# Clearing the query stack on VectorE and ScalarE, and loading the first tile rows earlier, in a two-layer attention and expert kernel

## What was changed

The clearing of `qst` (128 partitions, 8,192 columns of float32) leaves GpSimd: VectorE clears heads 0 to 5 ahead of its first statistics, ScalarE heads 6 to 15 with a copy of zeros ahead of its first activation. `fill_stacks` waits for both in a semaphore of its own. In both layers, at the end of pair 0, the loads of the first 8 tiles' rows (with their waits for the scatter) are issued ahead of the copies into the second half of pair 1's stacks, where they stood behind them.

```diff
@@ -56,6 +56,7 @@
 H1, KV1, DH1, DL1 = 8, 2, 128, 32
 SCALE1 = 128 ** -0.5
 CA1 = P + SEQ
+ZEROED_BY_DVE = 6
 STACK = ((0, 0), (1, 0), (0, 1))
 KROWS = len(STACK) * DL1
 STACK_LOADS = (len(STACK) * (1 + HG), 2 * len(STACK))
@@ -334,6 +335,7 @@
         s.const, s.wload, s.w1load, s.vload, s.rload = (
             sem(x) for x in ("const_loaded", "w_loaded", "w1_loaded", "vectors_loaded", "router_loaded"))
         s.xload = [sem(f"x_loaded{q}") for q in range(4)]
+        s.queries_zero = sem("queries_zeroed")
         s.zero, s.zstore, s.out = sem("zeroed"), sem("empty_stored"), sem("out_stored")
         s.lload, s.vec_ps, s.vec_sb, s.dve = sem("later_loaded"), sem("vectors_turned"), sem("vectors_sb"), sem("dve_step")
 
@@ -546,7 +548,8 @@
                         for k in range(MADE[n]):
                             store_made(n, 0, k)
                         if n == 0:
-                            sp.wait_ge(s.zero, 15)
+                            sp.wait_ge(s.zero, 14)
+                            sp.wait_ge(s.queries_zero, 2)
                         for b in range(2):
                             fill_stacks(n, 0, b)
                         load_experts(n, (4, 2)[n], (6, 4)[n])
@@ -557,6 +560,11 @@
                             elif kind == "MT":
                                 fill_max(n, it, g)
                             elif kind == "B" and g[1] == NU[n] - 1 and it < PAIRS - 1:
+                                if it == 0 and g[0] == 1:
+                                    all_scattered(sp, n)
+                                    sp.wait_ge(s.zstore, 64)
+                                    for x in plan.pop((0, 0)):
+                                        load_rows(n, *x)
                                 fill_stacks(n, it + 1, g[0])
                         if it == 0 and i - 1 in EXPERT_STEPS[n] and EXPERT_STEPS[n][i - 1] + 2 < E:
                             e = EXPERT_STEPS[n][i - 1] + 2
@@ -566,9 +574,6 @@
                         if it and i % 2:
                             for x in plan.pop((it, i // 2), []):
                                 load_rows(n, *x)
-                    if it == 0:
-                        all_scattered(sp, n)
-                        sp.wait_ge(s.zstore, 64)
                     for at in sorted(x for x in plan if x[0] == it):
                         for x in plan.pop(at):
                             load_rows(n, *x)
@@ -590,7 +595,7 @@
                         rows = ytok[n][k * TOK + q * QT:k * TOK + (q + 1) * QT, :]
                         sp.dma_start(yt[k][:, 4 * q:4 * q + 4, :], rows.rearrange("(t p) c -> p t c", p=P)).then_inc(s.yt_load[q], 16)
                 if n == 0:
-                    sp.wait_ge(s.zero, 16)
+                    sp.wait_ge(s.zero, 15)
                     load_biases(1)
             for q in range(4):
                 sp.wait_ge(s.x_out, q + 1)
@@ -613,7 +618,6 @@
             for i in range(4):
                 pool.memset(ones32[:, i, D0 * i:D0 * i + D0], 1.0).then_inc(s.zero, 1)
             pool.memset(f32(kst[:]), 1.0).then_inc(s.zero, 1)
-            pool.memset(f32(qst[:]), 0.0).then_inc(s.zero, 1)
 
             for n in range(2):
                 l = L[n]
@@ -669,6 +673,9 @@
                     else:
                         act.activation(o, x_, ACT.Copy).then_inc(s.lgt_sb, 1)
 
+            act.wait_ge(s.zero, 4)
+            act.activation(qst[:, ZEROED_BY_DVE:, :].rearrange("p h (k c) -> p (h k) c", c=P),
+                           zeros.unsqueeze(1).broadcast_to([P, 4 * (H0 - ZEROED_BY_DVE), P]), ACT.Copy).then_inc(s.queries_zero, 1)
             act.wait_ge(s.vec_ps, 1)
             act.activation(vcol[:], M[:, 0:16], ACT.Copy).then_inc(s.vec_sb, 1)
             sqrt_sd(0)
@@ -1345,6 +1352,7 @@
                     x_ = V.tensor_copy(xs[n][k][:, :, P + 1:P + 2].rearrange("p t a -> p (t a)"), rs[:, 5 + k, :])
                 x_.then_inc(s.rows, 1)
 
+            V.memset(f32(qst[:, 0:ZEROED_BY_DVE, :]), 0.0).then_inc(s.queries_zero, 1)
             row_stats(0, base3, slice(0, NT))
             norm_rows(0, base3, xn3, slice(0, NT))
             dve.wait_ge(s.zero, 13)
```

## The computation

```python
x = L0_attn_x                                   # 8 x 256 x 128, float32
xn = _layernorm(x, axis=-1)
x = x + _L0_attn_ref(xn, ...) + _L0_ffn_ref(xn, ...)   # 16 heads of 8, window 32; top 2 of 8 experts, gelu
xn = _layernorm(x, axis=-1)
x = x + _L1_attn_ref(xn, ...) + _L1_ffn_ref(xn, ...)   # 8 heads of 128 on 2 latent K/V heads, causal; top 1 of 8 experts, relu
return x
```

## Baseline

| what | us |
|---|---|
| timed runs, median (lowest to highest) | 563.26 (563.17 to 564.55) |
| the profiled execution's own time | 558.77 |
| its span | 556.6 |
| TensorE busy in the span | 459.0 (82%) |
| VectorE busy | 280.4 (50%) |
| ScalarE busy | 210.4 (38%) |
| GpSimd busy | 125.7 (23%) |
| TensorE's share of the chain that ended last | 69% |

### Its profile

One profiled execution on the slowest core, in us unless ns is written; L12 is line 12 of the kernel. 1 busy time (PEld: TensorE's weight loads), 2 busy tenths in 40 slices (PEclk: granted clock), 3 DMA queues, 4 the chain that ended last, 5 costly groups with the idle time before them and its releaser, 6 DMA issues.

```text
span 556.6 us, 11427 instructions
## 1 busy us (share of the span) xinstructions
PE 459.0 (82%) x4031; PEld 348.1 (63%) x4032; DVE 280.4 (50%) x668; ACT 210.4 (38%) x349; POOL 125.7 (23%) x133
## 2 busy tenths in 40 slices
PE   1753979689999699999899885659779979988991
PEld 1542866567867567767668664447457657766761
DVE  6757780345423245513254537776365366356354
ACT  2421004243478243478244450501414613632530
POOL 9002775002221202221202230037001120220220
PEclk9975558989999989999999997855989999999997
DMA  7996795311133301133300260395750640470005
GB/s 232 216 92 196 229 151 147 106 30 33 34 107 78 89 7 35 31 108 77 87 15 22 69 180 2 99 243 168 212 102 25 187 105 6 134 160 11 18 16 155
DMA packets 74295, 55.87 MB, mean 100 GB/s; under 512 B 15085, under 2 KB 65656, under 8 KB 74248
## 3 DMA queue, kind: packets, MB, share of 16 engines
q1 hardware_dynamic: 70728, 47.95, 36.2%
q0 software_dynamic: 3520, 7.27, 4.2%
HBM read 32.98 MB, written 21.87 MB: 99 GB/s over the span
## 4 chain that ended last, share of the span: by engine, by line
PE 69%; DVE 16%; issue 4%; DMA 4%; ACT 3%; SPq 2%; POOL 1%; DVEq 0%; ACTq 0%; POOLq 0%
PE S L804 23%; PE HB L1061 10%; PE M L804 10%; PE XY L804 9%; PE AT L1071 5%; DVE vm L1488 3%; PE HB L1064 2%; DMA ytr<-ytok 2%; PE XY L1053 1%; PE S L808 1%; DMA ytok<-tr 1%; SPq L510 1%; DVE cn L1488 1%; DVE ln L1166 1%; PE S L810 1%
## 5 line engine op out<-in xcount | busy, mean ns | idle before, releaser
L637 POOL DMA_INDIRECT ytok<-tr x62 | 59.2, 955 | 320.8 <-DVE tr L1503 317.7
L804 PE MATMUL S<-cb 128*128 128x320 bf16 (+2 forms) x448 | 111.6, 303 | 13.4 <-DVE vm L1455 4.9
L804 PE MATMUL S<-kst,qst 96*128 96x160 f32 (+2 forms) x384 | 86.2, 345 | 0.0
L1462 DVE TENSOR_REDUCE mx<-S 128x4 f32<-128x640 f32 x64 | 52.6, 824 | 43.4 <-PE S L804 43.4
L804 PEld LDWEIGHTS S<-kst,qst 96*128 96x128 f32 x384 | 67.2, 230 | 3.8
L804 PEld LDWEIGHTS S<-cb 128*128 128x128 bf16 x448 | 39.8, 105 | 47.4 <-issue 17.8
L1061 PE MATMUL HB<-wt,tr 128*128 x124 | 66.4, 618 | 1.0 <-ACT tr L742 1.0
L804 PE MATMUL XY<-wt,ah 128*128 x496 | 66.4, 277 | 0.1
L804 PE MATMUL S<-qst,kst 98*128 98x320 f32 (+1 forms) x192 | 65.7, 430 | 0.0
L804 PEld LDWEIGHTS XY<-wt,ah 128*128 128x128 f32 x496 | 60.2, 192 | 1.8 <-issue 1.4
L804 PE MATMUL M<-pt,vm 128*32 128x160 f32 (+2 forms) x768 | 47.9, 322 | 14.9 <-DVE base L1419 7.9
(11 more groups left out here) (233 smaller groups left out, 626.8 us busy)
## 6 DMA issues: line engine op xcount, KB each, us to landing
qst<-qd SPq DMA_DIRECT2D x24, 256.0 KB
wt<-in_L_ffn_W SPq DMA_DIRECT2D x16, 256.0 KB, 4.6
wt<-in_L_ffn_w SPq DMA_DIRECT2D x16, 256.0 KB, 4.4
tr<-xbuf SPq DMA_DIRECT2D x62, 65.0 KB, 2.6
kst<-kd SPq DMA_DIRECT2D x24, 128.0 KB
qst<-qd SPq DMA_DIRECT2D x96, 32.0 KB
ytr<-ytok SPq DMA_DIRECT2D x12, 256.0 KB, 4.4
xbuf<-trr SPq DMA_DIRECT2D x1, 2496.0 KB, 17.6
```

The lines of the kernel that those rows point to most:

```text
L637: pool.indirect_dma_start(ytok[n], bass.IndirectOffsetOnAxis(ap=xrow[:, k, P:P + 1].bitcast(I32), axis=0), ys[:, t % YSLOT, :], None).then ...
L804: return mm_(o, w, x, start=start, stop=stop, skip_group_check=True)
L1462: V.tensor_reduce(mx[:, b, 2 * u:2 * u + 2, :].rearrange("p x t -> p t x"), S[:, b2:b2 + 2, 0:2 * KW].rearrange("p t (x k) -> p t x k", x= ...
```

## A guess before measuring

The prediction took one long dependent chain to set the end, with both touched stretches on it. Gains of 1.9 (front), 3.9 (pairs 0 to 1) and 0.5 (layer 1) sum to 6.3 us, giving 557.0 us, range 553.5 to 561.0.

## On the chip

Change in run time: -1.0%.

| | before | changed |
|---|---|---|
| first three runs, median us | 563.26 | |
| timed side by side, 20 runs each, median us | 561.43 | 555.64 |
| ratio, 95% interval | | 0.9896 (0.9869 to 0.9923) |
| span of the profiled execution, us | 556.6 | 551.8 |
| granted TensorE clock over the span | 0.899 | 0.904 |

The change makes the kernel 1.0% faster, about 5.8 us. The sign is not in doubt. The changed kernel's median holds one slow run, which the ratio leaves out.

The account below looks back on a forecast made before the run.

Parts of the forecast that it names:

- 1.9 us from the front: Start of the kernel: the second unit of scores follows the first at about 54.8 instead of 56.67; gain 1.9 us.
- Held VectorE: Start: GpSimd's clearing holds VectorE's small operation until 13.36; without it that ends near 9.0, layer norm 3.5 us earlier.
- 3.9 us between pairs 0 and 1: Between pairs 0 and 1: rows issued before the last copies end TensorE's 4.61 us wait; attention output gains 3.9 us.
- 0.5 us in layer 1: Same place in layer 1: little wait for the rows there, so moving their loads gains 0.5 us.
- Later copies cost nothing: Stack copies behind the moved row loads: they land 2 to 3 us later, for scores that come much later.
- The way to a slower kernel: VectorE's clearing held until 6.4, statistics at 9.6 instead of 3.6, row loads delaying the stack: 565.5 us; slower 0.05.

## Review

### Why the prediction was right, and where one step was wrong

**The main cause of the gain is the earlier loads of the tile rows.** With the rows moved alone, and the stack still cleared by GpSimd, the kernel took 552.17 us against 558.57, ratio 0.9897 (0.9861 to 0.9933), as large a gain as the whole change's 0.9896 in its first set of runs. With the clearing moved alone it took 558.0, ratio 0.9983 (0.996 to 1.0006). In a second set of runs the whole change gave 0.984 (0.9808 to 0.9873), so that the clearing adds something to the rows is not excluded.

The forecast was 557.0 us, 6.3 below the 563.26 of before. The measured ratio, 0.9896, is 5.8 us on about 560. That the total came so near is in part luck: it counted 1.9 us from the front, which are not there, and fell short elsewhere.

- **Held VectorE: right.** The step said that VectorE's small operation, 4.61 us long, was held by GpSimd's clearing, and that the layer norm would move forward by 3.5 us once it went. The operation took 0.17 us in the changed kernel, and the square root started at 8.99 us in place of 13.40, 4.4 us earlier (3.6 with the clearing moved alone).
- **1.9 us from the front: this step failed.** The forecast said that the first scores, held by the stack copies, could start at about 53.4 us and the second unit, which had waited for the value rows until 56.67, at about 54.8. The failed term is the end of that second wait: the copies' issue was taken to end at 51.35 us in every run, and 2 us were allowed for their landing. In two profiles of the changed kernel the issue of these copies ended at 53.8 and 51.5 us and the scores started 3.0 and 3.3 us after that; with the clearing moved alone, 51.1 us and 3.9. The second unit came at 58.06, 56.01 and 56.30. So the front moved TensorE's wait from the value rows to the transfer of the stack (7.95, 3.62 and 3.04 us in the three), and the term was between -1.4 and +0.7 us. Even that is within what executions differ by: with the rows moved alone, and the front as it was, the second unit came at 55.19. The reason given, that SyncE's queue and not VectorE paces these copies, was the right one, taken too lightly. With four expert loads issued behind the copies in both kernels, the second unit came at 52.43 with the new clearing and at 55.34 with GpSimd's, and the medians were 549.23 and 551.0 us; the intervals of the two ratios overlap, so a worth of the clearing in that order is likely and not shown.
- **3.9 us between pairs 0 and 1: right.** The attention output now starts 2.27 us after VectorE's reciprocal, where it took 6.09: 3.8 us. Another 0.4 us comes up to the second expert tile, where TensorE is no longer slow. After its 4.61 us of standing still its granted clock was 0.50, the lower of its two levels (1.2 and 2.4 GHz), from 110 to 116 us. In the changed kernel, where it does not stand so long, it was 1.00 from 107 to 119, as in all the profiles with the rows moved, and the first expert matmuls took 1.12 us for 1.91. In all, 4.3 us.
- **0.5 us in layer 1: right in size, but not in the profile of before.** There TensorE's wait of 0.67 us for the rows was hidden behind VectorE. It cost time only where TensorE came earlier: with the clearing moved alone it stood 1.86 us, and the value copy came 2.60 us after the reciprocal in place of 2.13, 0.5 us. The changed kernel is 1.1 us shorter here than the kernel before (5.98 us for 7.12), all of it ahead of that wait. The granted clock was 0.56 from 406 to 408 us in the kernel before and 1.00 in the others, after TensorE had stood 2.34 us for VectorE; with the clearing alone it stood as long, and the clock stayed. Why it fell in one and not in the other is open; the wait for the rows came after the fall and did not cause it.
- **Later copies cost nothing: right.** The last was issued 3.7 us later, and no scores waited for them.
- **The way to a slower kernel did not occur.** VectorE's clearing was not held until 6.4 us: it ran from 1.45 to 4.07, and the statistics started at 3.98 in place of 3.58.

Of the measured 5.8 us (4.3 to 7.4 by the interval) the traces thus place 4.3 us at the start of pair 1 and 0.5 us in layer 1, and nothing certain at the front; the remaining 1 us is not placed. Open remains why the same kernel gave 0.984 (0.9808 to 0.9873) in a second set of runs on another occasion. Its profile is 3.8 us shorter than the first one's; 2.5 us of that are there by the end of pair 0, where the stack copies started at 46.20 us in place of 48.51, and 1.0 us more are added between pair 1 and layer 1, which no run took apart.

### What to carry to other kernels

Two waits can stand close behind each other on one path: when a forecast takes one away, price what is behind it by its own end, the landing included, and give the term the smaller of the two steps. When one engine issues all transfers in order, look for loads that already have what they wait for but stand behind copies that still wait and are wanted later; moving them cost nothing here, and saved the clock's fall at the start of pair 1 as well as the wait. A part of a change that measures as nothing may be worth something once the wait behind it is shorter: here the traces point that way, and the timed runs do not settle it. And compare a mark with a kernel that leaves the code ahead of it alone, before a difference of 1 or 2 us between two executions is put down to a change.

### What the runs showed that was not expected

- The table `in_c_dump`, 39 KB in rows of 8 bytes, holds the queue of transfers far longer than its size suggests: its issue took 9.0 to 9.9 us, and the next transfer's issue took another 8.4 to 10.5 us in the kernel before, the change (both profiles) and its two halves. It landed 21.9 to 24.8 us after its issue. From 26 to 36 us in the kernel before, the DMA engines were busy throughout, while what they moved fell to 7 GB/s from 32 to 34 us. That it is the rows' size that does this was only argued; no run changed it.
- The stores of keys and queries of pair 0, 512 KB each, landed 5.6 to 8.0 us after their issue in the kernel before, in the changed one's two profiles and in the two halves of the change. With the four expert loads moved behind it was 8.6 and 7.5 us for the changed kernel, which issued them at 33.20 and 35.61 us, and only 4.2 us for the one with GpSimd's clearing, which issued them at 36.41 and 37.69: the stores issued earlier still landed later (41.8 and 43.1 us, against 40.6 and 41.9). What held them no run took apart; the table above landed between 39.0 and 41.8 us in all seven profiles.
- Clearing 3,072 float32 columns took VectorE 2.62 us, and 8,192 took GpSimd 6.93 us: about 1.17 and 1.18 columns per ns, nearly the same rate.
